# Second edge loop of a two-layer graph network: constant operands of VectorE moved from SBUF to PSUM

### Which function is being tuned?

```python
x = x + layer0(relu(layernorm(x)), edge_weight, src, dst)   # maximum over the edges of a target
h = relu(layernorm(x))
W = w_comp @ weight                         # 8 types out of 4 bases
msg = (h @ W[type])[src]                    # one message per edge
agg = segment_sum(msg, dst)
x = x + relu(h @ root_weight + agg + bias)
```

### What does the change do?

The lanes, the type numbers and the mixture coefficients are copied once, at the start of the second edge loop, into one unused PSUM bank (`psK1`), and the loop reads them from there. The per-edge coefficients `coef` are no longer a tensor in SBUF: the reduction writes them into another unused PSUM bank (`psC1`), and L1193 reads them from there. The order of the instructions is the same but for the three copies and one wait in front of DVE's list; semaphores of the loop and all other operands are as they were.

```diff
+        consts_kept = sem("consts_kept")
...
-                coef = sb("coef", [P, TPI, NB], fp32)
...
+                psK = ps("psK1", [P, GE])
+                psC = ps("psC1", [P, GE])
+                assert W + NR + NB * NR <= GE and TPI * NB <= GE
+                laneP = psK[:, 0:W]
+                rel_noP = psK[:, W:W + NR]
+                compP = psK[:, W + NR:W + NR + NB * NR].rearrange("p (b r) -> p b r", b=NB)
+                coef = psC[:, 0:TPI * NB].rearrange("p (t b) -> p t b", b=NB)
...
                         dve.wait_ge(l1_iota, 1)
+                        nc.vector.tensor_copy(laneP, lane[:, :]).then_inc(consts_kept, 1)
+                        nc.vector.tensor_copy(rel_noP, rel_no[:, :]).then_inc(consts_kept, 1)
+                        nc.vector.tensor_copy(compP, compb[:, :, :]).then_inc(consts_kept, 1)
+                        dve.wait_ge(consts_kept, 3)
...
-                                                    rel_no[:, :].unsqueeze(1).to_broadcast([P, TPI, NR]),
+                                                    rel_noP.unsqueeze(1).to_broadcast([P, TPI, NR]),
...
-                                                              compb[:, b, :].unsqueeze(1).to_broadcast([P, TPI, NR]), ALU.mult)
+                                                              compP[:, b, :].unsqueeze(1).to_broadcast([P, TPI, NR]), ALU.mult)
...
-                            nc.vector.tensor_tensor(hot[:, q % 2, :, :], lane[:, :].unsqueeze(1).to_broadcast([P, 2 * GT, W]),
+                            nc.vector.tensor_tensor(hot[:, q % 2, :, :], laneP.unsqueeze(1).to_broadcast([P, 2 * GT, W]),
```

### Where does the old version spend its time?

The page is one execution under the profiler, slowest core; times in us unless marked ns, Lnnn a source line. Parts: engine busy times, 40 slices in busy tenths (PEclk is TensorE's granted clock), DMA queues, the critical chain, the costliest instruction groups (busy, mean ns, idle before and its releaser), DMA issues. The chain is left out here.

```text
span 8470.9 us, 99083 instructions
## 1 busy us (share of the span) xinstructions
PE 5867.6 (69%) x23786; PEld 4104.9 (48%) x23786; DVE 4035.6 (48%) x7228; ACT 921.4 (11%) x1415; POOL 6241.1 (74%) x6283
## 2 busy tenths in 40 slices
PE   6887888887878888888755555555555555555555
PEld 5555555555555555555544444444444444444443
DVE  5555555555555555555643333333333333333333
ACT  3111111111111111111300000000000000000001
POOL 4777777777777777777277777777777777777775
PEclk8899889899899889888877777877777877777777
DMA  6333333333333333333311111111111111111112
GB/s 181 98 99 98 96 97 98 98 98 98 98 98 97 98 98 97 97 98 98 92 50 50 50 50 50 50 50 50 50 50 50 50 50 50 50 50 50 50 50 66
DMA packets 452816, 644.75 MB, mean 76 GB/s; under 512 B 156658, under 2 KB 273082, under 8 KB 452260
## 3 DMA queue, kind: packets, MB, share of 16 engines
q0 software_dynamic: 200704, 411.44, 17.8%
q1 hardware_dynamic: 239284, 226.22, 9.3%
q10 hardware_dynamic: 12768, 6.42, 0.3%
HBM read 615.44 MB, written 28.13 MB: 76 GB/s over the span
## 5 line engine op out<-in xcount | busy, mean ns | idle before, releaser
L1099 POOL DMA_INDIRECT hT<-h_tab,idxs x3136 | 3212.8, 1024 | 963.3 <-issue 944.6
L552 POOL DMA_INDIRECT G<-p_tab,idxs x3136 | 3027.0, 965 | 972.1 <-issue 950.7
L1117 PE MATMUL psA<-S,hT 128*128 128x256 f32 x3136 | 1137.3, 541 | 891.3 <-DMA hT<-h_tab,idxs 577.6
L671 DVE TENSOR_TENSOR_SCAN R<-mk,R,psM 128x512 f32<-128x512 bf16 x784 | 1003.2, 1280 | 1565.8 <-PE psM L587 1540.2
L1117 PE MATMUL psA<-hT 128*128 128x256 f32 x3136 | 968.6, 477 | 865.9 <-DMA hT<-h_tab,idxs 812.5
L1117 PEld LDWEIGHTS psA<-S,hT 128*128 128x128 f32 x3136 | 873.9, 286 | 1154.8 <-issue 659.6
L1117 PEld LDWEIGHTS psA<-hT 128*128 128x128 f32 x3136 | 752.5, 246 | 1123.1 <-issue 809.4
L578 PE MATMUL psZ<-ident,G 128*128 128x128 f32 x3136 | 518.2, 289 | 715.5 <-DMA G<-p_tab,idxs 714.8
L587 PE MATMUL psM<-Z,w 128*128 128x512 f32 x1568 | 991.4, 719 | 0.0
L640 ACT ACTIVATE Z<-psZ,b1c 128x512 f32<-128x512 f32 x784 | 538.9, 687 | 3411.0 <-PE psZ L583 3407.5
L583 PE MATMUL psZ<-oh,Qw 65*128 65x512 f32 x1568 | 882.7, 646 | 10.9 <-DMA Qw<-q_tab 10.9
(11 more groups left out here) (87 smaller groups left out, 3122.3 us busy)
## 6 DMA issues: line engine op xcount, KB each, us to landing
mk<-marks SPq DMA_DIRECT2D x392, 256.0 KB
G<-p_tab,idxs POOLq DMA_INDIRECT x3136
pl<-marks SPq DMA_DIRECT2D x392, 128.0 KB
hT<-h_tab,idxs POOLq DMA_INDIRECT x3136, 2.5
Qw<-q_tab SPq DMA_DIRECT2D x784, 32.0 KB
xa<-in_x SPq DMA_DIRECT2D x14, 448.0 KB, 4.9
p_tab<-pr SPq DMA_DIRECT2D x14, 448.0 KB, 3.3
oh<-in_w SPq DMA_DIRECT2D x392, 4.0 KB
```

The source lines that it names most:

```text
L552: pool.indirect_dma_start(G[:, r, j, :], None, p_tab, bass.IndirectOffsetOnAxis(ap=idxs[:, s, j:j + 1], axis=0)).then_inc(gathered[r], 16)
L671: nc.vector.tensor_tensor_scan(R[:, b, :], mk[:, r // 2, b * GE:(b + 1) * GE], psM[:, b, :], R[:, 1 - b, GE - 1:GE], ALU.add, ALU.max).the ...
L1099: pool.indirect_dma_start(G[:, s, j, :], None, h2_tab, bass.IndirectOffsetOnAxis(ap=idxs[:, s, j:j + 1], axis=0)).then_inc(l1_gathered[q], 16)
L1117: ins = nc.tensor.matmul(psA[:, b, u * NB * W:(u + 1) * NB * W], G[:, 2 * q + u, j, :], S[q // 2 % 2][:, q % 2, u * GT + j, :, :].rearrang ...
```

### What were the times without the change?

| what | value |
|---|---|
| median of three runs | 8492.97 us |
| time of the profiled execution | 8472.75 us |
| its span, first to last instruction | 8470.9 us |
| POOL busy | 6241.1 us, 74% of the span, 6283 instructions |
| PE busy | 5867.6 us, 69% |
| DVE busy | 4035.6 us, 48% |
| ACT busy | 921.4 us, 11% |
| mean granted TensorE clock | 0.839 |

### What was predicted before the run?

POOL's back-to-back issue of gathers was taken to bound the second loop. From the profiled 8472.75 us, - 249.3 + 0.5 gave 8223.9; from the median 8492.97, - 248.8 gave 8244 us (2.9% faster), range 8223 to 8285.

### What happened to the run time?

The edit saved 3.1% of the run time.

The changed kernel takes 8220.74 us, the median of four runs (8218.23 to 8227.52), against 8490.43 us (8486.82 to 8494.88): the ratio is 0.9688, 95% interval 0.9676 to 0.9699, 3.1% faster. (The two medians alone give 0.9682.) The forecast was 8244 us, 2.9% faster. The profiled execution took 8227.52 us, its span 8225.5 us.

A forecast was written before the change was run, and what follows sets the result against it.

The forecast's parts named there:

- The bound: Second edge loop: it lasts as long as POOL needs to issue 3136 gathers one behind the other, 1.332 us each.
- The gain of 249.3 us: Second-loop gathers: delays vanish, their total falls from 3212.8 us to 2963.5 us at the median, all off the span.
- the lower bound of 177 us: Second loop: the least gain, if it only reached the first loop's pace, 3999.1 us against 4176.1.
- the rival built on it: Gathers' side of the second loop: transfers or descriptors limit it to the first loop's pace, 8316 us; chance 5%.
- The cause: Second loop: DVE operations with two SBUF operands hold gathers until they end, by 0.48 and 0.85 us in the trace.
- The rival of the repeated operand: Second loop: an operand repeated for many elements causes the delay, so reading it from PSUM changes nothing, 8493 us; chance 3%.
- No longer operations: Changed DVE operations of the second loop: a PSUM operand makes them no longer; means stay within some 5%.
- The cover of 7.37 us a block: DVE's wait at the row numbers in the second loop: 7.37 us a block stay to hide longer operations.
- Three copies, 0.5 us: Start of the second loop: three copies ahead of the first row-number copy add 0.5 us, between 0.3 and 1.
- The copies of row numbers, 0: L1161, 196 SBUF-to-SBUF copies in the second loop: taken to hold no gather, 0 us; at most 34 us.
- the step from the profiled execution to the median: Whole kernel: the median was taken to lie 20.2 us above the profiled execution, 8492.97 against 8472.75 us.

The follow-up runs named there:

- the control: Changed kernel plus three DVE operations per pair in front of S, 128x384, one operand in SBUF and one in PSUM, result unused: 8218.82 us, ratio 0.9696.
- the two kernels with one part alone: Kernel before with only the coefficients in PSUM (8245.77 us, ratio 0.9726), or with only the lanes in PSUM (8436.27 us, ratio 0.9953).
- the run with copies: Changed kernel plus three plain 128x384 copies from SBUF to SBUF in front of S for each pair, result unused: 8254.10 us, ratio 0.9728.
- lanes alone: Kernel before with only the lanes in PSUM; coefficients, type numbers and mixture stay in SBUF: 8436.27 us, ratio 0.9953.
- coefficients alone: Kernel before with only coef in PSUM; lanes, type numbers and mixture stay in SBUF: 8245.77 us, ratio 0.9726.
- the shift: Kernel with only coef in PSUM, plus two DVE operations with one SBUF and one PSUM operand in front of each hot: 8271.34 us, ratio 0.9748.
- the added operations: Changed kernel plus three DVE operations per pair in front of S, 128x384, both operands in SBUF, neither read repeatedly: 8274.13 us, ratio 0.9760.

### Why was the prediction right?

**The bound.** POOL issues gathers back to back in the second loop, before and after ("issue" 944.6 and 953.6 us). That each us taken off the gathers comes off the span is shown: 253.8 us off the gathers, 253.6 off the loop.

**The gain of 249.3 us.** It measured 253.8. The median after is 944 ns and the mean also, where 945 and 946 were forecast; the lower bound of 177 us, from the pace of the first loop, was too careful, and the rival built on it did not come: no other limit came up at 1.25 us a gather.

**The cause.** That the second SBUF operand holds the gather was read from rows; the control with PSUM and the two kernels with one part alone show it. The rival of the repeated operand falls twice: `hot` still reads `relc` repeatedly from SBUF after the change and holds nothing, and operations without any repeated operand do hold gathers. The page of the Trainium skill that the prediction quotes for both sides, "SBUF — State Buffer", section "Who interferes with whom", infers that making descriptors needs the write interface alone, so that tensor_tensor would leave such transfers alone; the kernel here measures otherwise for gathers by row numbers, by 253.8 us. The same section of the Trainium skill says that copies can run in a mode that contends with GpSimd; the 29.4 us that plain copies cost agree with it.

**No longer operations.** Right within 8 ns, for repeated reads from PSUM and for writes to it, which no row of before had shown. The cover of 7.37 us a block was there: three more operations for each pair used up over a third of it (1446.1 us of wait became 927.1) with no effect.

**Three copies, 0.5 us.** Timeline of the profile after, start of the loop:

```profile
4242.73 0.23 DVE L1161 COPY psK<-lane 128x64 f32<-128x64 f32 x1 [16.97 <-DMA compb<-in_comp_t]
...
4243.22 0.33 DVE L1172 COPY idxs<-idx 128x16 int32<-128x16 int32 x3
```

The copy of row numbers starts 0.49 us behind the first of them.

**The copies of row numbers, 0.** Right: no gather is over 961 ns, although plain copies can hold gathers, as the run with copies showed. In the changed kernel one starts 0.19 us behind the start of a gather:

```profile
6003.21 0.94 POOL L1106 DMA_INDIRECT hT<-h_tab,idxs  x1 [0.30 <-issue]
...
6003.40 0.17 DVE L1172 COPY idxs<-idx 128x16 int32 x1 [7.81 <-DMA hT<-h_tab,idxs]
```

None of the 196 copies starts within 0.2 us ahead of a gather, and an operation that starts behind a gather's start doesn't hold it (counted below).

**What was off: the step from the profiled execution to the median.** The measured median is 23 us under the forecast and just under the low end of the range. 4.5 us of that are the gathers. The rest is close to the 20.2 us that I carried from the profiled execution of before to its median as if it belonged to the kernel after as well. After the change the profiled execution lies 6.8 us *above* its median. Part of such differences arises in stages that nothing changed: the second loop starts at 4236.8 us before, 4244.3 after, 4233.9 with lanes alone and 4245.2 with coefficients alone, a range of 11 us. The medians of the kernel before lie between 8480.0 and 8490.4 in four jobs. So the gain of the loop, 253.6 us between two profiled executions, falls short of the gain in time, 265 us by the ratio (0.0312 x 8490) and 269.7 by the medians, and what fills the 11 to 16 us isn't settled; the control, whose second loop has the same gathers, has a ratio of 0.9696, 258 us. One candidate is that the holds themselves differ between executions of the kernel before, and that the one that was profiled (8472.75 us, under all four of the timed runs) had few of them. Its runs spread from 8464.47 to 8494.88 us over all jobs, the four of the changed kernel from 8218.23 to 8227.52. But only one execution of before was profiled, so this is not shown.

### What carries over to other kernels?

Where GpSimd issues gathers back to back, look at the spread of their durations, not at the mean: a fixed time with a long tail means that something holds them, and the timeline names it by what ends a fixed time before the long ones end. An operand that is read over and over can live in an unused PSUM bank, here at no cost in VectorE's time (within 8 ns an operation), and a slower form of an operation may be the better one if it leaves the gathers alone. What one operation will give could not be read off by attribution here (35 us for 96), since each hold moves the beat for the next; the sum over all of them could (253.8 us for 249.3), because the floor, the median gather, is known.

### What did the runs show of the hardware that was not expected?

Whether an operation of VectorE holds a gather turns on which starts first: `hot` 0.08 us ahead of a gather costs 0.48 us, 0.11 us behind it nothing, with a gather that takes 0.94 us in all. The turn is sharp. I counted `hot` and `S` of the kernel before, those of them that still read two SBUF operands in the kernels with one part alone and with the shift, and the added operations and copies: all 584 that started 0.06 to 0.20 us ahead of a gather's recorded start held it until they ended, and none of the 820 that started between 0.02 us ahead of it and 0.20 us behind it did. In between 38 of 156 did. So a gather is safe from an operation that starts no earlier than about 0.04 us ahead of it, and it loses time to an earlier one only if that ends later than some 0.12 us into the gather (0.94 less 0.82). A copy of 128x384 float32 within SBUF, 400 ns, holds gathers with its one operand, while a reduction with one operand and operations with one operand from PSUM do not.
